# Eight cores, recurrent block and quantised feed-forward: the normalised x of the residual is added in the down stage by GpSimd, and the output projection's sums get eight buffers

### What does this kernel compute?

```python
xn = layernorm(x)
# attention-like layer on xn
Q, K, V = split(layernorm(xn) * gamma + beta) @ W_in + b_in
K, V = rotary(K), rotary(V)
A = 0.5 * sum_over_rows(cos_sim(K) * cos_sim(V)) + 0.5
s = (A * Q) @ W_out + b_out + xn          # the residual is the normalised x
# quantised feed-forward on xn
h = silu(xn @ Wg.T) * (xn @ Wu.T)
g = silu(h @ Wd.T)
out = x + s * g
```

### Which lines change?

In the output projection GpSimd's normalisation and the loads x_y are gone: VectorE adds bias and PSUM tile in one operation, into one of eight xs buffers, and for a tile t of 8 or more waits for the store of tile t - 8. In the down stage GpSimd normalises the x_f that is loaded there anyway into xnf and adds it to s_f, ahead of VectorE's multiplication. GpSimd issues the loads of woB for blocks 2 and 3 in a loop of their own, each part one projection tile after the last, and the places that waited for four store semaphores wait for eight.

```diff
@@ -290,12 +290,12 @@
     qT = at(0, 64).al("qT", [128, 4, NKT, 512], BF16)
     woB = [at(170 - 16 * i, 16).al(f"woB{i}", [128, NKT, 512], BF16) for i in range(2)]
     boB = [at((192, 186)[i], 2).al(f"boB{i}", [128, 512], F32) for i in range(2)]
-    xs = [at((194, 196, 188, 190)[i], 2).al(f"xs{i}", [128, 512], F32) for i in range(4)]
-    x_y = [at(198 + 2 * i, 2).al(f"x_y{i}", [128, 512], F32) for i in range(4)]
+    xs = [at((194, 196, 198, 200, 202, 204, 188, 190)[i], 2).al(f"xs{i}", [128, 512], F32) for i in range(8)]
 
 
     hT = [at((108, 0)[i], 44).al(f"hT{i}", [128, NHT, 512], BF16) for i in range(2)]
     wdB = [at(64, 44).al("wdB0", [128, NHT, 512], BF16), at(152, 44).al("wdB1", [128, NHT, 512], BF16)]
+    xnf = [at(196 + 2 * i, 2).al(f"xnf{i}", [128, 512], F32) for i in range(2)]
     RA = at(44, 20)
     fst = [RA.al(f"fst{i}", [128, 512], F32) for i in range(2)]
     sdB = [RA.al(f"sdB{i}", [128, 512], F32) for i in range(2)]
...
@@ -505,16 +504,9 @@
                     e.wait_ge(d_qs[b], 16 * NQ)
             e.dma_start(qT[:, n], q_scr[n]).then_inc(d_q[n], 16)
 
-        def load_xy(t):
-            j, il = t // 16, t % 16
-            if t == 0:
+        def load_bo(j):
+            if j == 0:
                 e.wait_ge(v_a, 1)
-            if t >= 4:
-                e.wait_ge(g_xs, t - 3)
-            e.dma_start(x_y[t % 4], x_in[il * 128:(il + 1) * 128,
-                                         j * 512:(j + 1) * 512]).then_inc(d_xy[t % 4], 16)
-
-        def load_bo(j):
             if j >= 2:
                 e.wait_ge(v_s, 16 * (j - 1))
             e.dma_start(boB[j % 2], row(b_out[j * 512:(j + 1) * 512])
...
@@ -529,8 +521,6 @@
             if k >= 0 and k % 3 == 0 and k // 3 < len(A_ROT):
                 load_a_rot(k // 3)
             if i == NU - 4:
-                for t in range(4):
-                    load_xy(t)
                 load_bo(0)
             if i == NU - 3:
                 e.wait_ge(t_m, 7 * (NU - 2))
...
@@ -566,8 +554,8 @@
                                          j * 512:(j + 1) * 512]).then_inc(d_xf[t % 3], 16)
 
         e.wait_ge(t_y, 64)
-        for i in range(4):
-            e.wait_ge(d_ss[i], 16 * 16)
+        for i in range(8):
+            e.wait_ge(d_ss[i], 16 * 8)
         load_sd(0)
         load_xs(0)
         load_xs(1)
...
@@ -740,17 +728,22 @@
             load_wo_part(1, part)
         for b in (2, 3):
             e.wait_ge(d_hs[b], 16 * NGU // 4)
+        for j in (2, 3):
+            for part in range(4):
+                e.wait_ge(t_y, 16 * (j - 1) + part)
+                load_wo_part(j, part)
+        for b in range(8):
+            e.wait_ge(d_ss[b], 16 * 8)
         for t in range(64):
-            il = t % 16
-            if 16 <= t < 48 and il in (2, 4, 6, 8):
-                if il == 2:
-                    e.wait_ge(t_y, 16 * (t // 16))
-                load_wo_part(t // 16 + 1, il // 2 - 1)
-            e.wait_ge(d_xy[t % 4], 16 * (t // 4 + 1))
-            if t >= 4:
-                e.wait_ge(d_ss[t % 4], 16 * (t // 4))
-            e.tensor_scalar(xs[t % 4], x_y[t % 4], nmA[:, il:il + 1], rstdA[:, il:il + 1],
-                            ALU.add, ALU.mult).then_inc(g_xs, 1)
+            gi = t // 32 * 8 + t % 8
+            if t >= 2:
+                e.wait_ge(g_nf, 2 * t - 2)
+            e.wait_ge(d_xf[t % 3], 16 * (t // 3 + 1))
+            e.tensor_scalar(xnf[t % 2], x_f[t % 3], nmA[:, gi:gi + 1], rstdA[:, gi:gi + 1],
+                            ALU.add, ALU.mult).then_inc(g_nf, 1)
+            e.wait_ge(g_nf, 2 * t + 1)
+            e.wait_ge(d_sf[t % 3], 16 * (t // 3 + 1))
+            e.tensor_tensor(s_f[t % 3], s_f[t % 3], xnf[t % 2], ALU.add).then_inc(g_nf, 1)
 
     def prog_vector(e):
         count = [0]
...
@@ -1096,12 +1089,15 @@
         for j in range(4):
             for il in range(NT):
                 t = j * 16 + il
-                e.wait_ge(g_xs, t + 1)
                 if il == 0:
                     e.wait_ge(d_bo[j % 2], 16 * (j // 2 + 1))
-                own(e.tensor_tensor(xs[t % 4], xs[t % 4], boB[j % 2], ALU.add))
+                if t == 6:
+                    for b in (2, 3):
+                        e.wait_ge(d_hs[b], 16 * NGU // 4)
+                if t >= 8:
+                    e.wait_ge(d_ss[t % 8], 16 * (t // 8))
                 e.wait_ge(t_y, t + 1)
-                e.tensor_tensor(xs[t % 4], xs[t % 4], ps[O_BANKS[t % 8]], ALU.add).then_inc(v_s, 1)
+                e.tensor_tensor(xs[t % 8], boB[j % 2], ps[O_BANKS[t % 8]], ALU.add).then_inc(v_s, 1)
                 if 6 <= il < 14 and j < 3:
                     scale_wo(j + 1, 2 * (il - 6))
                     scale_wo(j + 1, 2 * (il - 6) + 1)
...
@@ -1116,7 +1112,7 @@
                 e.wait_ge(v_o, t - 1)
             e.tensor_tensor(fst[t % 2], ps[O_BANKS[t % 8]], sdB[q % 2], ALU.mult).then_inc(v_fd, 1)
             e.wait_ge(a_fd, t + 1)
-            e.wait_ge(d_sf[t % 3], 16 * (t // 3 + 1))
+            e.wait_ge(g_nf, 2 * t + 2)
             own(e.tensor_tensor(s_f[t % 3], s_f[t % 3], fst[t % 2], ALU.mult))
             e.wait_ge(d_xf[t % 3], 16 * (t // 3 + 1))
             e.tensor_tensor(s_f[t % 3], s_f[t % 3], x_f[t % 3], ALU.add).then_inc(v_o, 1)
```

More of the change, by code:

```diff
@@ L321, in build_program @@
     d_bo = [sem("d_bo0"), sem("d_bo1")]
-    d_xy = [sem(f"d_xy{i}") for i in range(4)]
-    d_ss = [sem(f"d_ss{i}") for i in range(4)]
+    d_ss = [sem(f"d_ss{i}") for i in range(8)]
     d_hs = [sem(f"d_hs{i}") for i in range(8)]
@@ L343, in build_program @@
     v_ap, g_rd, v_ar, v_a = sem("v_ap"), sem("g_rd"), sem("v_ar"), sem("v_a")
-    v_wo, g_xs, t_y, v_s = sem("v_wo"), sem("g_xs"), sem("t_y"), sem("v_s")
+    v_wo, g_nf, t_y, v_s = sem("v_wo"), sem("g_nf"), sem("t_y"), sem("v_s")
     d_wn = sem("d_wn")
@@ L544, in prog_sync @@
         for t in range(64):
-            if t + 4 < 64:
-                load_xy(t + 4)
             if t % 16 == 2 and t < 48:
@@ L549, in prog_sync @@
             e.wait_ge(v_s, t + 1)
-            e.dma_start(s_scr[t // 16, t % 16], xs[t % 4]).then_inc(d_ss[t % 4], 16)
+            e.dma_start(s_scr[t // 16, t % 16], xs[t % 8]).then_inc(d_ss[t % 8], 16)
         def load_sd(q):
@@ L1366, in prog_scalar @@
         e.wait_ge(v_s, 64)
-        for b in range(4):
-            e.wait_ge(d_ss[b], 16 * 16)
+        for b in range(8):
+            e.wait_ge(d_ss[b], 16 * 8)
         for s in range(4):
```

### What did one profiled run look like?

How to read it: one execution, slowest core, us unless ns; L and a number is a source line. 1 busy time by engine, 2 the same in 40 slices (tenths; PEclk the granted TensorE clock), 3 DMA queues, 4 the chain that set the end, 5 groups by cost and what they waited for, 6 DMA issues and landing times.

```text
span 2608.1 us, 37042 instructions; the slowest of 8 cores (2591.4 to 2608.1 us)
## 1 busy us (share of the span) xinstructions
PE 2536.9 (97%) x12144; PEld 1171.0 (45%) x12144; DVE 1446.5 (55%) x2157; ACT 637.8 (24%) x848; POOL 523.2 (20%) x528
## 2 busy tenths in 40 slices
PE   5999999999999999999999999999989999999999
PEld 4444444444444444444444444444434444444444
DVE  5578787754776766777665655555443333222332
ACT  3532232333442423323332332320000000000000
POOL 4655444213110000333220000003221000000000
PEclk9999999999999999999999999999999999999999
DMA  9625332559763555866768455448997544455521
GB/s 270 132 45 101 72 83 63 122 123 209 165 145 69 121 112 108 172 129 147 152 111 135 91 102 98 88 140 221 249 277 242 199 135 167 165 190 178 163 94 68
DMA packets 143931, 368.51 MB, mean 141 GB/s; under 512 B 16896, under 2 KB 57984, under 8 KB 135040
## 3 DMA queue, kind: packets, MB, share of 16 engines
q0 software_dynamic: 28400, 118.54, 27.7%
q1 hardware_dynamic: 84240, 166.85, 20.8%
q10 hardware_dynamic: 31104, 80.75, 9.2%
HBM read 409.10 MB, written 98.57 MB: 195 GB/s over the span
## 4 chain that ended last, share of the span: by engine, by line
PE 86%; DVE 5%; DMA 5%; issue 2%; ACT 1%; POOL 0%; DVEq 0%; SPq 0%; ACTq 0%; POOLq 0%
PE ps L1454 54%; PE ps L1559 23%; PE ps L1548 5%; DMA s_scr<-xs 3%; PE ps L1421 3%; DMA x_t<-x 1%; DVE sumB L852 1%; DMA q_scr<-qst 1%; PE ps L1448 0%; DVE xT L852 0%; DVE bnst L767 0%; DVE wA L879 0%; DVE wS L866 0%; DVE e L810 0%; DVE m L950 0%
## 5 line engine op out<-in xcount | busy, mean ns | idle before, releaser
L1559 PE MATMUL ps<-wdB,hT 128*128 128x512 bf16 x2816 | 607.9, 379 | 0.0
L1454 PE MATMUL ps<-xT,wS 128*128 128x512 bf16 x2048 | 484.2, 379 | 1.0 <-ACT m4s L1247 1.0
L1559 PEld LDWEIGHTS ps<-wdB,hT 128*128 128x128 bf16 x2816 | 275.5, 98 | 332.2
L1454 PEld LDWEIGHTS ps<-xT,wS 128*128 128x128 bf16 x2048 | 200.4, 98 | 243.9 <-issue 3.5
L1454 PE MATMUL ps<-xT,wA 128*128 128x512 bf16 x1024 | 243.6, 381 | 10.7 <-DVE m L950 10.7
L1454 PE MATMUL ps<-xT,wB 128*128 128x512 bf16 x1024 | 241.9, 379 | 6.4 <-DVE wS L867 5.2
L1117 DVE TENSOR_TENSOR fst<-ps,sdB 128x512 f32<-128x512 f32 x64 | 44.3, 691 | 365.6 <-PE ps L1559 347.7
L1454 PE MATMUL ps<-sumB,wS 128*128 128x512 bf16 x1024 | 243.6, 381 | 0.0
L1454 PE MATMUL ps<-sumB,wA 128*128 128x512 bf16 x1024 | 242.9, 380 | 0.0
L1454 PE MATMUL ps<-sumB,wB 128*128 128x512 bf16 x1024 | 241.9, 379 | 0.0
L1373 ACT ACTIVATE fst<-fst 128x512 f32<-128x512 f32 x64 | 40.3, 630 | 800.1 <-DVE fst L1117 800.1
(11 more groups left out here) (107 smaller groups left out, 2557.1 us busy)
## 6 DMA issues: line engine op xcount, KB each, us to landing
wdB<-wd_scr ACTq DMA_DIRECT2D x24, 1408.0 KB, 13.8
wA<-wg POOLq DMA_DIRECT2D x49, 512.0 KB, 6.8
wB<-wu POOLq DMA_DIRECT2D x49, 512.0 KB, 10.2
h_scr<-hst ACTq DMA_DIRECT2D x176, 128.0 KB, 3.1
wd_scr<-wd POOLq DMA_DIRECT2D x64, 352.0 KB, 12.7
hT<-h_scr ACTq DMA_DIRECT2D x16, 1408.0 KB, 13.2
x_t<-x SPq DMA_DIRECT2D x16, 1024.0 KB, 17.8
x_h<-x SPq DMA_DIRECT2D x32, 512.0 KB, 8.9
```

The lines of the kernel that those rows point to most:

```text
L1454: ins = e.matmul(ps[bank], a[:, k, :], b[:, k, :], start=(first and k == 0), stop=(last and k == 7), skip_group_check=not (first and last))
L1559: ins = e.matmul(ps[O_BANKS[t % 8]], hT[il // 4][:, k, il % 4 * 128:(il % 4 + 1) * 128], wdB[SLOT_OF[n]][:, k, :], start=(k == 0), stop=(k ...
```

### How fast was the old version?

| | us |
|---|---|
| time, median of 3 runs | 2622.99 (2614.36 to 2627.9) |
| the profiled execution's own time | 2609.66 |
| its span, the slowest core (core 3) | 2608.1 |
| spans of the 8 cores | 2591.4 to 2608.1 |
| TensorE busy | 2536.9 (97%) |
| of it the output projection's matmuls (line 1548) | 223.1 |
| of it the down stage's matmuls (line 1559) | 607.9 |
| VectorE busy | 1446.5 (55%) |
| ScalarE busy | 637.8 (24%) |
| GpSimd busy | 523.2 (20%) |

### What did the forecast say?

TensorE was taken to bound the projection; losing core 3's 8.5 us wait takes the slowest core from 2608.1 to about 2602 us, some 6 us gained. Timed runs lie above the profiled one: predicted 2615 us, range 2602 to 2627.

### Did it help?

The edit hardly moved the run time (-0.49%).

| | before | after |
|---|---|---|
| time, median, us | 2621.20 (2614.36 to 2627.9, 6 runs) | 2607.07 (2605.77 to 2611.45, 6 runs) |
| ratio | | 0.9951 (0.9934 to 0.9968) |
| profiled execution's own time | 2609.66 | 2608.61 |
| span of its slowest core | 2608.1 (core 3) | 2607.1 (core 4) |
| GpSimd busy | 523.2 | 617.7 |

Times are medians of undisturbed runs, here and in the experiments. The brackets behind a time are the lowest and the highest run, those behind a ratio its 95% interval.

What follows compares the result with a forecast made beforehand.

Steps and rivals of the forecast that it cites:

- TensorE's wait for scaled weights is the one hole, and it will vanish: Output projection, core 3: TensorE, otherwise nearly full, waits 8.5 us for woB before the fourth column block; expected to vanish.
- The gain is some 6 us, and 2615 us the time: Whole kernel: slowest core falls from 2608.1 to about 2602 us, where core 5 stands at 2602.5; predicted time 2615 us.
- The store must land before the fourth tile, and eight buffers give it 28 us: Projection: with four buffers a sum's store has 14 us of TensorE, one took 15.44; eight buffers allow 28 us.
- A little more if fewer transfers help elsewhere: Projection: 64 loads of 256 KB go where transfers are dense; perhaps a little gain beyond the 6 us, not sized.
- What is added in the down stage lies off the path: Down stage: GpSimd's pass 0.88 us plus add 1.40, 2.3 us a tile against TensorE's 9.5; VectorE idles 347.7 us.
- The opening of the down stage may be late: Down stage's start, strongest way to slower: landings 15 us beyond the banks' 66 us cover would give about 2638 us.

### Why was the prediction right in direction, and where its sum was too small?

The main cause: the change takes 64 loads of x, 16.8 MB (64 times 256 KB), out of a stage whose DMA engines were nearly full (busy 0.91 of the time at 256 GB/s; 0.70 at 185 GB/s after). With 60 of those loads alone taken out of the old kernel, four buffers and GpSimd kept, the ratio was 0.9936 (0.9916 to 0.9956), the whole gain. Stores of the sums landed in 3.8 us at the median in place of 8.2 (core 3 of each), and VectorE's wait for GpSimd, which waits for these stores, fell from 49.2 us of 135 to 6.2. VectorE scales the weights (woB) of the projection's next block between the sums; TensorE's wait for them, up to 8.5 us on a core in the old kernel's profiled execution, was gone on all cores.

- **"TensorE's wait for scaled weights is the one hole, and it will vanish": right.** It was absent on all eight cores after. With the scaling of the later blocks left out of the old kernel, and TensorE waiting for their loads alone, it never waited in that stage and the ratio was 0.9941 (0.9923 to 0.9958). In the old kernel's profile no core's TensorE waited for a bank, the other path from VectorE to TensorE.

- **"The gain is some 6 us, and 2615 us the time": too small, and this is the step that failed.** Measured were 2621.2 us down to 2607.1, or 14 us (13 by the ratio). The term that was mis-sized is TensorE's wait for woB. The 6 us were read off one profiled execution as 2608.1 less the next-slowest core without much of a wait, 2602.5; 2615 lies 8 us under the 2623.0 of the timed runs known then, so some 2 us were allowed for longer waits in them. The profiled execution was a mild one: its time, 2609.7 us, lies under the lowest of the timed runs, 2614.4. In nine runs of the old kernel on one chip the mean over all cores was 2605.7 us and the mean of the slowest core 2617.2; with the scaling left out, on the same chip, 2596.2 and 2601.6 (four runs). So without this wait an average core was 9.5 us faster and the slowest 15.6, while the waits in the profile average 2.9 us over its eight cores (22.9 us in all: 4.5, 4.3, 8.5, 4.2, 0.6, 0.8, and none on two). Part of the gap is that a wait was priced at its length: the core with the wait of 8.5 us took 10.4 us longer over the projection's matmuls than a core without one, as TensorE's granted clock was 0.50 right after it. The larger part is put down to longer waits in the timed runs; that is read from the difference of the two kernels, as these runs left no trace. The prediction saw that the timed runs lay 13 us higher; it should have asked which wait could grow with transfers, found this one where the change acts, and put much of the 13 us on it.

- **"The store must land before the fourth tile, and eight buffers give it 28 us": a true wait, but the gain did not need the buffers.** With four buffers in the changed kernel the ratio was 0.9945 (0.9932 to 0.9958). VectorE then waited 13.0 us for stores over 135 us and caught up. The old kernel with eight buffers, x loaded straight into them, gained 0.27%. There GpSimd idled 96.9 us for loads of x, as it had 93.6 us for stores, and SyncE stood still 45.5 us for a store before it issued a load. What eight buffers free of that wait would give while the loads stay is open.

- **"A little more if fewer transfers help elsewhere": the right term, treated as a remainder.** It was the main one. Putting the loads back into the changed kernel with four buffers, read by no engine, undid about half of the gain: 0.9975 (0.9963 to 0.9988) with them against 0.9945 without. A part of that may be SyncE's own wait for an earlier load, 17.6 us of 135, with stores behind it. What was left, a quarter of a per cent, is put down to the shorter chain of a sum, without GpSimd and a bias add of its own; that chain was not shortened alone. With the loads gone, neither a shorter chain nor more buffers adds anything that these intervals can show.

- **"What is added in the down stage lies off the path": right.** GpSimd's two operations took 0.99 and 1.37 us a tile, near the estimate of 0.88 and 1.40, in the 9.5 us that TensorE needs for one. With them left out of the changed kernel the ratio was 0.9953 (0.9939 to 0.9968), against 0.9951 with them. What the sum lacked is that VectorE's own operations there grew, from 0.69 us to 0.81 and 0.96; in a stage where VectorE idled over 300 us for TensorE it cost nothing. The last tile's operations kept their 0.69 us.

- **"The opening of the down stage may be late": no sign of it.** VectorE's first wait for a transfer was 20.8 us where it had been 18.0, and TensorE waited for nothing in that stage on any core of the changed kernel.

Why the two profiles show equal spans: in the profile after, six cores carry a wait of 6.3 to 10.9 us around 650 us, where ScalarE stands still for stores of q; in the old kernel's profile two cores did, with at most 6.2 us. That stage is the same program in both, and the wait stands in the profiles of all six experiments' kernels too, on two to five cores, up to 11.4 us. So this is read as the spread between executions. It was not tested further, and it is now the wait of TensorE that differs most between cores.

### What carries over to other kernels?

Where the DMA engines are full and an engine in program order waits for a landing, ask first which bytes need not move in that stage: data that a later stage loads anyway is free to be used there. Here that alone gave the whole gain with four buffers, and with these bytes gone eight buffers added nothing that could be measured. Before counting on more buffers, look whether the queue that issues the transfers itself waits for a landing: then the late store comes back by way of the load. And a wait for transfers has a spread: read its size on all cores, and compare the profiled execution's time with the timed runs before taking one trace's number for the gain.

### What did the runs show of the hardware?

VectorE's operations with both inputs in SBUF slowed beside GpSimd: s_f with x_f took 0.960 us in place of 0.692, s_f with fst 0.808 in place of 0.693, while the one that reads a bank of PSUM and one SBUF tile stayed at 0.691 us. The Trainium skill, "SBUF — State Buffer", section "Who interferes with whom", says that a VectorE instruction with two SBUF inputs contends with a GpSimd instruction that reads SBUF, and one with at most one such input, outside the two-port modes, does not. By that rule, these traces agree in all three operations.

Stores of 256 KB issued on SyncE's queue landed in 3.7 to 4.8 us at the median (by core) with the loads of x out of the old kernel, and in 7.1 to 8.2 us when these loads, 256 KB a tile, ran beside them; the loads were issued on the same queue as the stores, and weights and h moved on the queues of ScalarE and GpSimd in both. The Trainium skill, "DMA: Bandwidth & Descriptors", section "Queues, rings and completion order", says that each DMA engine takes turns between the queue rows that have work, a packet at a time. By that rule a store waits for whatever is ahead in its own row and shares the engine with the rest; the longer landings agree with it, but no run here separates the two, as the loads were not tried from another queue.

After TensorE had stood still for 8.5 us its granted clock was 0.50, the lower of its two levels (1.2 of 2.4 GHz), and single matmuls of the stage took up to 0.634 us; on a core that did not wait all of them took 0.379 us. On the eight cores of the old kernel's profile, the four with a wait of 4.2 to 8.5 us were 1.6 to 3.1 us later at the projection's last matmul than the wait itself explains.
